# Top-token selection split into two batches, 14 images in the image phase and 2 in the first token image

**Profile.** One profiled execution on the slowest core, in us unless ns is written; L12 is line 12 of the kernel. 1 busy time (PEld: TensorE's weight loads), 2 busy tenths in 40 slices (PEclk: granted clock), 3 DMA queues, 4 the chain that ended last, 5 costly groups with the idle time before them and its releaser, 6 DMA issues.

```text
span 896.2 us, 25329 instructions
## 1 busy us (share of the span) xinstructions
PE 735.4 (82%) x8916; PEld 670.5 (75%) x8917; DVE 539.3 (60%) x1842; ACT 449.1 (50%) x990; POOL 396.4 (44%) x426
## 2 busy tenths in 40 slices
PE   0689988898888886467999999999997489999950
PEld 0578777787777776246888888888887479999950
DVE  1767777777677773446777777777775523333315
ACT  1344455545544553024656666566663246666624
POOL 0444556556655562011555335543454115555540
PEclk9779999989999998568999999999999779999995
DMA  9734455656556544411111112121200425334427
GB/s 285 169 61 106 83 116 115 137 123 131 119 140 154 127 75 87 146 48 48 60 53 58 54 54 63 53 64 48 58 30 19 168 56 150 109 83 135 132 79 269
DMA packets 85400, 91.11 MB, mean 102 GB/s; under 512 B 9420, under 2 KB 69584, under 8 KB 85360
## 3 DMA queue, kind: packets, MB, share of 16 engines
q1 hardware_dynamic: 38864, 56.57, 19.8%
q10 hardware_dynamic: 41888, 25.53, 16.3%
q0 software_dynamic: 4608, 8.47, 2.9%
HBM read 47.59 MB, written 47.29 MB: 106 GB/s over the span
## 4 chain that ended last, share of the span: by engine, by line
PE 48%; issue 16%; DVE 14%; POOL 12%; DMA 5%; ACT 4%; POOLq 1%; SPq 0%; ACTq 0%; DVEq 0%
PE psum L1376 7%; PE psum L949 6%; PE psum L950 5%; PE psum L951 5%; POOL probs_sp L548 5%; PE psum L1172 4%; PE psum L1255 3%; POOL probs_sp L552 3%; DVE wqk L1719 2%; PE psum L1211 2%; DVE gsum L1463 2%; PE psum L1183 2%; DMA wbuf<-expert_scratch 2%; PE psum L1229 1%; DMA samp_i<-in_samp 1%
## 5 line engine op out<-in xcount | busy, mean ns | idle before, releaser
L625 POOL DMA_INDIRECT slot_scratch<-rowb,slot_i x64 | 67.9, 1060 | 153.6 <-DVE slot_i L1798 140.8
L664 POOL DMA_INDIRECT back_scratch<-ybuf,dest x80 | 77.9, 974 | 84.8 <-DVE ybuf L1959 69.9
L548 POOL TENSOR_TENSOR probs_sp<-probs_sp,gmax 128x1024 f32<-128x1024 f32 x32 | 60.9, 1903 | 101.9 <-DVE gmax L1458 101.9
L895 ACT ACTIVATE probs_sp<-psum,wbuf 128x256 f32<-128x256 f32 x160 | 67.0, 474 | 42.9 <-PE psum L951 42.8
L1376 PE MATMUL psum<-wbuf,probs_sp 128*128 128x128 f32 x640 | 78.6, 277 | 0.0
L1376 PEld LDWEIGHTS psum<-wbuf,probs_sp 128*128 128x128 f32 x640 | 75.4, 194 | 0.0
L552 POOL TENSOR_TENSOR probs_sp<-probs_sp,grec 128x1024 f32<-128x1024 f32 x32 | 61.0, 1905 | 28.0 <-DVE grec L1465 28.0
L1450 DVE TENSOR_TENSOR probs_sp<-psum,bias 128x512 f32<-128x512 f32 x64 | 41.1, 685 | 48.9 <-PE psum L996 48.9
L1172 PEld LDWEIGHTS psum<-ew,probs_sp 128*128 128x128 f32 x512 | 63.6, 191 | 6.6 <-issue 4.6
L1172 PE MATMUL psum<-ew,probs_sp 128*128 128x128 f32 x512 | 68.0, 278 | 0.0
L1942 DVE TENSOR_TENSOR xt_lo<-psum,xt_hi 128x256 fp32r<-128x256 f32 x40 | 17.0, 425 | 82.6 <-ACT xt_hi L890 82.6
(11 more groups left out here) (291 smaller groups left out, 2229.9 us busy)
## 6 DMA issues: line engine op xcount, KB each, us to landing
slot_scratch<-pad ACTq DMA_DIRECT2D x16, 1105.0 KB, 9.7
wbuf<-expert_scratch SPq DMA_DIRECT2D x12, 834.0 KB, 7.6
keep_scratch<-pack SPq DMA_DIRECT2D x32, 256.0 KB, 2.7
xall<-keep_scratch SPq DMA_DIRECT2D x64, 128.0 KB, 2.2
expert_scratch<-wbuf SPq DMA_DIRECT2D x11, 512.0 KB, 2.9
xbuf<-slot_scratch ACTq DMA_DIRECT2D x40, 130.0 KB, 2.2
xall<-rank_scratch SPq DMA_DIRECT2D x64, 64.0 KB
up_raw<-in_up SPq DMA_DIRECT2D x11, 256.0 KB, 3.2
```

The lines of the kernel that those rows point to most:

```text
L548: inc(pool.tensor_tensor(half_probs(hj), half_probs(hj), per_row(gmax, hj), ALU.subtract), "p_sub")
L625: pool.indirect_dma_start(d_rows_of[:, :], bass.IndirectOffsetOnAxis(ap=slot_i[:, k, t:t + 1], axis=0), rowb[:, t, :], None, bounds_check= ...
L664: pool.indirect_dma_start(d_back[:, :], bass.IndirectOffsetOnAxis(ap=dest[:, b, s:s + 1], axis=0), ybuf[:, b, s, :], None, bounds_check=IM ...
L895: ins = act.activation(acts_of[b][:, c, :], psum[:, hh, (c % 2) * SPAN:(c % 2 + 1) * SPAN], ACT.Gelu, bias=wbuf[:, b, W_B1 + c:W_B1 + c + 1])
```

**Starting point.**

| what | before |
|---|---|
| median of 3 runs | 901.02 us |
| the profiled execution's own time | 898.03 us |
| its span | 896.2 us |
| busy: PE / DVE / ACT / POOL | 735.4 / 539.3 / 449.1 / 396.4 us |
| the whole selection on DVE (9 copies in, 4 rounds, mask, scan, product, 9 copies out) | from 365.45 to 372.73 us |
| one `hot_tokens` on DVE | 0.68 to 0.69 us |
| first matmul of the token phase (L1183) | starts at 377.00 us |

**Computes.**

```python
# 16 images of 16x16 tokens, 128 channels
x = x + window_attention(group_norm(x))        # 16 heads, 8x8 shifted windows
t = tokens(x)                                  # (16, 256, 128)
t = t + prob_sparse_attention(layer_norm(t))   # with its own norms and a 128-512-128 relu network
t = t + experts(layer_norm(t))                 # 8 routed (top 2) and 2 shared

def prob_sparse_attention(x):                  # 8 heads of 16, TOP_U = 32
    M = max(s_samp) - mean(s_samp)             # one score for each image, head and token
    _, top_idx = top_k(M, 32)                  # the 32 top tokens of each image and head
    Q_top = Q[top_idx]
    ctx_top = softmax(Q_top @ K.T * scale) @ V
    ctx = mean(V) everywhere, ctx_top at top_idx
    return ctx @ Wo + bo
```

**Change tried.** The score tile is transposed twice: the columns of images 0 to 13 (`EARLY` = 112) in the image phase's step behind its last image, those of images 14 and 15 (16) ahead of the token phase's first image. VectorE selects the first batch between its other work of that image-phase step and the second between its work for the first token image. Each batch has its own copies in, rounds, mask, scan, product and copies out, on 112 and 16 partitions. SyncE loads K, V and the normed tokens of image 0 ahead of the last stores of the image phase, stores the first batch's ranks next, and stores the second batch's between the loads for image 8 and those for image 9. The transposes of the ranks are in two batches as well, and so is the copy to `rank_tok`.

```diff
@@ -423,10 +450,21 @@
                 keep_up(i - 5)
                 load_up(i - 4)
             next_x(IMGS - 1)
-            for im in range(IMGS - 5, IMGS):
+            for im in range(IMGS - 5, IMGS - 2):
                 keep_kv(im)
-                if im + 1 < IMGS:
-                    keep_norm(im + 1)
+                keep_norm(im + 1)
+            sp.wait_ge(S["kept_norm"], 16 * (IMGS - 1))
+            sp.wait_ge(S["kept_kv"], 16 * (IMGS - 2))
+            load_kv(0, 0)
+            load_kv(1, 0)
+            load_kv(2, 0)
+            keep_kv(IMGS - 2)
+            sp.wait_ge(S["pk_out"], 9)
+            sp.dma_start(d_rank[0:EARLY, :], pk_out[0:EARLY, :]).then_inc(S["p2_in"], 16)
+            keep_norm(IMGS - 1)
+            sp.wait_ge(S["p2_in"], 16)
+            load_rank(0)
+            keep_kv(IMGS - 1)
             keep_up(NE)
             sp.wait_ge(S["wtab"], 16 * (NE + 1))
             for at, n in enumerate((0, NE - 1, NE)):
@@ -434,48 +472,22 @@
                 sp.dma_start(up_hi[:, at, :].bitcast(F32), src[:, 0:FF]).then_inc(S["p2_in"], 16)
                 sp.dma_start(up_lo[:, at, :].bitcast(F32), src[:, FF:2 * FF]).then_inc(S["p2_in"], 16)
...
-            sp.wait_ge(S["pk_out"], 9)
-            sp.dma_start(d_rank, pk_out[:, :]).then_inc(S["p2_in"], 16)
-            sp.wait_ge(S["p2_in"], 16 * 7)
-            sp.wait_ge(S["kept_norm"], 16 * IMGS)
-            sp.wait_ge(S["kept_kv"], 16 * IMGS)
-
...
-            load_kv(0, 0)
-            load_kv(1, 0)
-            load_rank(0)
-            load_kv(2, 0)
-            with sp.Fori(0, IMGS - 1) as i:
+            def next_image(i):
                 load_kv(0, i + 1)
                 load_x1(i)
                 load_kv(1, i + 1)
                 load_rank(i + 1)
                 load_kv(2, i + 1)
+
+            with sp.Fori(0, IMGS // 2) as i:
+                next_image(i)
+            sp.wait_ge(S["pk_out"], 18)
+            sp.dma_start(d_rank[EARLY:BH, :], pk_out[0:BH - EARLY, :]).then_inc(S["p2_in"], 16)
+            sp.wait_ge(S["p2_in"], 16 * 8)
+            sp.wait_ge(S["kept_norm"], 16 * IMGS)
+            sp.wait_ge(S["kept_kv"], 16 * IMGS)
+            with sp.Fori(IMGS // 2, IMGS - 1) as i:
+                next_image(i)
             load_x1(IMGS - 1)
...
-            act.wait_ge(S["pk_mm"], 2)
-            inc(act.activation(rank_tok[:, :, 0:BH], B[:, 0:TOK].rearrange("p (t c) -> p t c", t=TILES), ACT.Copy), "rank_tok")
+            def ranks_out(bank, n, lo, hi):
+
+                act.wait_ge(S["pk_mm"], 2 * n)
+                inc(act.activation(rank_tok[:, :, lo:hi],
+                                   bank[:, 0:TILES * (hi - lo)].rearrange("p (t c) -> p t c", t=TILES),
+                                   ACT.Copy), "rank_tok")
+
+            ranks_out(psum[:, 1, :], 1, 0, EARLY)
             body(0, ffn=False, mix=False, late=False)
             body(1, mix=False, late=False)
+            ranks_out(psum[:, 2, :], 2, EARLY, BH)
             body(2, late=False)
             with act.Fori(3, IMGS) as i:
                 body(i)
...
                                     q1[:, across(t)], bdk[:, :, 0:SAMP], start=True, stop=True)
                 inc(ins, "ss_mm")
 
-            def step(im, new=True, mid=True, old=True, ahead=True):
+            def score_tr(bank, lo, hi, copied=0):
+
+                pe.wait_ge(S["score"], 2 * hi // AH)
+                after(pe, "pt_act", copied)
+                for t in range(TILES):
+                    ins = pe.transpose(bank[0:hi - lo, across(t)], score[:, t, lo:hi], ident)
+                inc(ins, "pk_mm")
+
+            def rank_tr(bank, n, count):
+
+                pe.wait_ge(S["pk_out"], 9 * n)
+                for t in range(TILES):
+                    ins = pe.transpose(bank[:, t * count:(t + 1) * count], pk_out[0:count, across(t)],
+                                       ident[0:count, 0:count])
+                inc(ins, "pk_mm")
+
+            def step(im, new=True, mid=True, old=True, ahead=True, picks=False):
                 if new:
                     qk(im, 0)
                     qk(im, 1)
...
@@ -1097,6 +1132,8 @@
                     probs_tr(im - 1, 1)
                 if new:
                     qk(im, 3)
+                if picks:
+                    score_tr(G, 0, EARLY, 3 * IMGS - 2)
                 if old:
                     norm_tr(im - 2)
                 if new:
...
@@ -1138,14 +1175,11 @@
             with pe.Fori(4, IMGS - 1) as i:
                 step(i)
             step(IMGS - 1, ahead=False)
-            step(IMGS, new=False, ahead=False)
-            step(IMGS + 1, new=False, mid=False, ahead=False)
-
-
-            pe.wait_ge(S["score"], 2 * IMGS)
-            for t in range(TILES):
-                ins = pe.transpose(A[:, across(t)], score[:, t, :], ident)
-            inc(ins, "pk_mm")
+            step(IMGS, new=False, ahead=False, picks=True)
+            norm_tr(IMGS - 1)
+            qkv(IMGS - 1)
+            rank_tr(psum[:, 1, :], 1, EARLY)
+            sampled(IMGS - 1, False)
 
             def up(x, k, hh, ffn=True):
 
...
@@ -1321,15 +1355,14 @@
                     att_mm(a)
 
             pe.wait_ge(S["k1_sb"], IMGS)
-            pe.wait_ge(S["pk_out"], 9)
-            for t in range(TILES):
-                ins = pe.transpose(B[:, across(t)], pk_out[:, across(t)], ident)
-            inc(ins, "pk_mm")
+            pe.wait_ge(S["init"], 7)
+            score_tr(D, EARLY, BH)
+            body(0, ffn=False, mix=False, late=False)
             pe.wait_ge(S["p2_in"], 16 * 7)
-            pe.wait_ge(S["init"], 7)
-            body(0, ffn=False, mix=False, late=False)
             body(1, mix=False, late=False)
+            rank_tr(psum[:, 2, :], 2, BH - EARLY)
             body(2, late=False)
+            pe.wait_ge(S["rank_tok"], 2)
             with pe.Fori(3, IMGS) as i:
                 body(i)
             body(IMGS, attend=False)
...
+                        inc(dve.tensor_copy(dst, src) if to_plain else dve.tensor_copy(src, dst), name)
+
+            ROUNDS = TOPU // 8
+            PICK = 2 * ROUNDS + 3
+
+            def scores_in(n, bank, at):
+
+                dve.wait_ge(S["pk_mm"], at)
+                reorder(bank[0:(EARLY, BH - EARLY)[n], 0:TOK], pk_score[0:(EARLY, BH - EARLY)[n], :, :], True, "pk_in")
+                dve.wait_ge(S["pk_in"], 9 * n + 9)
+
+            def rounds(n, lo, hi):
+                rows_of = slice(0, (EARLY, BH - EARLY)[n])
+                flat = pk_score[rows_of, :, :].rearrange("p r c -> p (r c)")
+                for k in range(lo, hi):
+                    if k:
+                        dve.wait_ge(S["pk_c"], PICK * n + 2 * k)
+                    inc(dve.max(pk_top[rows_of, :], flat), "pk_c")
+                    dve.wait_ge(S["pk_c"], PICK * n + 2 * k + 1)
+                    inc(dve.match_replace(flat, pk_top[rows_of, :], flat, PICKED), "pk_c")
+
+            def ranks(n):
+                rows_of = slice(0, (EARLY, BH - EARLY)[n])
+                flat = pk_score[rows_of, :, :].rearrange("p r c -> p (r c)")
+                flat_rank = pk_rank[rows_of, :, :].rearrange("p r c -> p (r c)")
+                dve.wait_ge(S["pk_c"], PICK * n + 2 * ROUNDS)
+                inc(dve.tensor_scalar(pk_mask[rows_of, :], flat, PICKED, None, ALU.is_equal), "pk_c")
+                dve.wait_ge(S["pk_c"], PICK * n + 2 * ROUNDS + 1)
+                dve.wait_ge(S["init"], 3)
+                inc(dve.tensor_tensor_scan(flat_rank, pk_mask[rows_of, :], pk_zero[rows_of, :], 0.0, ALU.add, ALU.add),
+                    "pk_c")
+                dve.wait_ge(S["pk_c"], PICK * n + 2 * ROUNDS + 2)
+                inc(dve.tensor_tensor(flat_rank, flat_rank, pk_mask[rows_of, :], ALU.mult), "pk_c")
+
+            def ranks_back(n):
+                rows_of = slice(0, (EARLY, BH - EARLY)[n])
+                dve.wait_ge(S["pk_c"], PICK * n + PICK)
+                if n:
+                    dve.wait_ge(S["p2_in"], 16)
+                    dve.wait_ge(S["rank_tok"], 1)
+                reorder(pk_out[rows_of, :], pk_rank[rows_of, :, :], False, "pk_out")
 
...
@@ -1609,41 +1691,17 @@
             with dve.Fori(4, IMGS - 1) as i:
                 step(i)
             step(IMGS - 1, ahead=False)
-            step(IMGS, new=False, ahead=False)
+            probs_out(IMGS - 1, 2)
+            scores_in(0, G, 1)
+            rounds(0, 0, 2)
+            second(IMGS - 2)
+            rounds(0, 2, ROUNDS)
+            heads_out(IMGS - 1)
+            ranks(0)
+            query_scores(IMGS - 2)
+            ranks_back(0)
+            residual(IMGS - 1)
             step(IMGS + 1, new=False, mid=False, ahead=False)
-
-
-            pieces = [(0, 0, WS, WS // 2), (1, 0, WS // 2, WS + WS // 2), (1, WS // 2, WS // 2, 0)]
-
-            def reorder(window, plain, to_plain, name):
-                w5 = window.rearrange("p (w x r c) -> p w x r c", w=2, x=2, r=WS)
...
@@ -1860,9 +1918,20 @@
             dve.wait_ge(S["rank_tok"], 1)
```

(71 more changed lines are left out.)

**After the run.** New time over old: 0.9916, so faster.

Over the timed runs the changed kernel takes 892.71 us, the median of 20 runs (887.9 to 908.58), against 902.57 for 20 runs of the kernel before. The ratio is 0.9916, with a 95% interval of 0.9888 to 0.9943: taken on the 901.02 us of before, that is 7.6 us less, somewhere between 5.1 and 10.1. Both medians hold some slow executions, longer through a low clock, which every ratio here leaves out; two profiles further down (the changed kernel again, and without the second rounds) come from such executions, so only short stretches of them are read, never their spans. The profiled execution took 889.37 us, with a span of 887.5 where the kernel before had 896.2.

A forecast was written before the change was run, and what follows sets the result against it. No engine is full where the change acts; a single chain of waits sets the time. From the transpose of the scores on, 12.2 - 0.9 - 1.6 - 0.4 = 9.3 us saved, giving 891.7 us, likely 888.0 to 896.0.

The forecast's parts named there:

- the rest of the token phase: Token phase after the first token image: should follow, only shifted, with the second store of ranks in the load queue's slack.
- selection and transfers leave the chain together: Last score to first token matmul: only the 16-column transpose, hot_tokens and hops stay, 0.9 us, saving 11.3 of 12.2.
- The first batch holds up the last image: DVE in the last image: two rounds, mask, scan, product and nine copies put the residual and its chain 1.6 us later.
- The second batch costs 0.2 us: First token image: 7.3 us of DVE work falls into idle gaps; only mask and scan overrun theirs, by 0.4 us.
- the loose step: Clock in the first token image: at 0.50, rising about as late after the image's start as before.
- The strongest objection: Clock at half through the second token image, or key loads held up, for 9 us: 901 us, not faster; no separate chance.

**Why the prediction was right.**

The prediction was 891.7 us, 9.3 less than before, with a range of 888.0 to 896.0. The measured median is 892.71 us, and the ratio of 0.9916 (0.9888 to 0.9943) makes it 7.6 us less, 5.1 to 10.1. Direction and range held; the size is a little under the forecast, by less than the interval is wide. One step missed: the rest of the token phase was to follow shifted, and it is about 1.2 us longer.

**The main cause.** The first matmul of the token phase waited for the whole selection of top tokens, the store of the ranks and the load of image 0's keys behind the last image's scores. The change makes all three ready earlier, and the way from the last score to that matmul went from 12.44 us (12.04 in a second profile) to 0.92 us in both profiles of the changed kernel.

**Both halves of the change are needed.** With image 0's loads moved alone, the way is 10.33 us, because the matmul still needs the ranks, and the kernel takes 0.9984 of the time before (0.9942 to 1.0027). With the selection divided alone, it is 8.66 us, because the keys are requested behind the expert tables, and the ratio is 1.0001 (0.9963 to 1.0039). The interval of each part alone includes a ratio of 1; together they give 7.6 us. With the selection divided alone the way is 3.8 us shorter, but the last image is held up, and the token loop is longer, by the amounts told below, and that takes the gain up. The matmul starts at the later of its two inputs, so the gain is not a sum of the parts. The prediction's step, that selection and transfers leave the chain together and save 11.3 of 12.2 us, was right: counted from the start of the last score it is 11.5 of 12.44, or 11.1 of 12.04 by the second profile of the kernel before.

**The first batch holds up the last image by 1.3 to 1.9 us**, where 1.6 was forecast. The heads' copy and the residual stand in VectorE's queue behind the rounds and the copies out. The stretch from image 14's statistics to image 15's residual is 12.31 us before and 13.81 with the divided selection when TensorE runs image 14's projections at the low clock, and 10.40 and 12.25 when it runs them at the high one. The pair in which the clock fell a little later, the loads alone with 11.94 and the second profile of the changed kernel with 13.21, gives 1.3. With only the nine copies that end the first batch put behind the residual, it is 13.04 at the low clock, 0.8 less. In the first pair of profiles this was invisible, 12.31 before and 12.25 after, since the clock was low in the one (0.57 of full speed over the 4 us of the projections) and high in the other (1.00).

**The second batch costs 0.2 us**, where 0.4 was forecast. From the first matmul of image 0 to that of image 1 it takes 18.42 us in all three profiles without a second batch there and 18.57 to 18.60 in the four with all of it. Leaving out its four rounds, 4 us of work, gives 18.66, so the rounds cost nothing. What remains lies with the mask, scan and product: the softmax's reciprocal begins 1.98 us after the maximum without them and 2.17 with them in the queue, with the rounds or without. That these three are the 0.2 was read from the timeline and not tried alone.

**Each pass of the token loop is 0.1 us longer**, and the prediction had nothing for it: it said that the rest of the token phase should follow, shifted. From image 4 to image 15 it takes 204.35 to 204.51 us in three profiles with the undivided selection, also with the loads moved, and 205.55 to 205.75 in five with the divided one, 1.2 us more on the mean. The 0.1 stands at the turn of VectorE's loop, ahead of the first instruction of the pass, where the engine is idle for 0.25 us before and 0.35 after, though the code of the pass is the same. Why is not known; no run tries it. The second batch's store, which sits among the loads for images 8 and 9, is not it, as the images around it take 18.7 us like the others.

**Fewer partitions save no work.** On the 16 partitions of the second batch, `max` takes 413 ns, and on the 112 of the first 426. The Trainium skill, in the opening of "DVE: scalar operands, raw-bit mode, write accounting and state across instructions", says that one instruction goes through its elements in lockstep across all 128 partitions; by that rule both batches cost what one did, and the trace agrees.

**The clock was the loose step.** The prediction had it low in the first token image and rising as late after its start as before. It is low there in both, 0.50 of full speed, which is the level of 1.2 GHz. But it rises at moments that differ from run to run, 18.6 and 19.4 us after the first token matmul in the two profiles of the kernel before and 20.1 and 21.6 in those of the changed kernel, and that moves single stretches by more than some terms of the sum. From image 15's residual to its last score it takes 11.0 or 11.7 us in the two profiles of the kernel before and 13.0 to 13.1 in five others, one of which has only the loads moved; it is 11.15 with the whole change and the nine copies put behind the residual. So the 1.3 us that the last score came later after the residual in the changed kernel can come without the divided selection, and can be absent with it. Whether the order of the changed kernel makes it more likely is open: all four profiles with the copies ahead of the residual had it, and in them TensorE was idle for 4.8 us ahead of that stretch, where the kernel before has 3.8. The Trainium skill, in "TensorE: Matmul & The Clock Gate", section "What's actually happening", says that the gate lets through half or all of the pulses by how busy TensorE has been of late. The stretch agrees in its two levels. The idle times ahead of it, 3.8 us before and 4.8 after, were followed by matmuls at the low level in both first profiles, but in the second profile of the kernel before the same 3.8 us were followed by the high level.

**What stays open.** The terms as measured give 11.1 to 11.5, less 1.3 to 1.9, less 0.2, less 1.2 for the loop, so 7.8 to 8.8 us, while the timed runs say 7.6 with an interval from 5.1 to 10.1. If the later last score is a cost too, its 1.3 us or more bring the sum to 7.5 or less. The clock's scatter in the following images is as large as that: from the first to the second token image's maximum it takes 16.05 and 16.44 us in the kernel before, 16.83 with the loads alone, and 16.5 to 17.3 in the five profiles with the divided selection. The strongest objection, that a clock staying low through the second token image or late key loads would eat the gain, did not come true: in the changed kernel the clock is at 0.96 from 387 to 394 us, and the first token matmul waits for no load.

**What to carry to other kernels.**

When a phase waits for a selection over everything before it and for loads, move both or neither: the phase starts at the later of the two, and here each alone was worth nothing measurable while together they were worth 7.6 us. Work moved into an engine's idle time is free only if it also ends before the next instruction of that queue can start; ask of each piece what stands behind it, and put what is needed last (here the copies out) behind what is needed first. Before a term of 1 or 2 us is read from a pair of profiles, look at the granted clock of that stretch in both, since two effects of this size can cancel, as they did here. And compare a later pass of a loop that was not edited: here 0.1 us in each pass came to 1.2, more than the 0.2 of the second batch.

**What the runs showed of the hardware.**

- The same program ran the same stretch at either level of TensorE's clock: four score matmuls of image 15 took 1.55 us at the high level (362.25 to 363.80 in the first profile of the kernel before) and 2.90 at the low one (362.84 to 365.74 in that of the changed kernel), and the kernel with the copies moved had the high level again.
- A load of the keys took 2.0 to 2.3 us from issue to landing in three profiles, and the store of the ranks 1.69 in both of the kernel before, while the last of the six expert-table loads, behind five others in the queue, took 4.3 with the selection divided alone. Behind those tables the small load of the keys was issued 6.6 us after the last score in that run; ahead of them, in the changed kernel, the first token matmul did not wait for it.
- At the turn of the token loop VectorE was idle for 0.25 us ahead of its next instruction in the kernel before and for 0.35 in the changed kernel, in every pass from the fourth on (a little more in the two ahead of them), with the same instructions in the pass. What sets this time is not known.
